# Where GpSimd issues the token gather in a fused attention and expert kernel

## The diff under test

On GpSimd the gather of unit i+2 moves from the end of turn i to a place behind the squares of tile i+1, still behind the wait for the transposes of unit i+1. The token numbers for it are copied at the beginning of the turn, after a wait for the gather before. The copy of the target rows' numbers moves behind the squares too. On VectorE the query-key bias of tile i+1 moves between the copy that merges the two blocks of scores and the reduction that takes their maxima.

```diff
-            def rms_norm(t, base):
-
+            def squares(t):
                 pool.wait_ge(s["qk_biased"], t + 1)
                 nc.gpsimd.tensor_tensor(sq, qkb[:, :], qkb[:, :], ALU.mult).then_inc(s["sq_ready"], 1)
+
+            def rms_norm(t, base):
                 wait("ss_ready", t + 1)
...
-            def gather(t, base):
-
-                step(nc.gpsimd.tensor_copy(toks[:, :], tok_of[:, bass.ds(t * US, US)]), base)
-                pool.sem_inc(s["pool_held"], 1)
+            def next_toks(t):
+                if not (isinstance(t, int) and t == 0):
+                    wait("xg_loaded", t * (16 * US))
+                nc.gpsimd.tensor_copy(toks[:, :], tok_of[:, bass.ds(t * US, US)]).then_inc(s["toks_ready"], 1)
+
+            def gather(t):
+                wait("toks_ready", t + 1)
                 for n in range(US):
                     nc.gpsimd.indirect_dma_start(
...
             def turn(i, base, ahead=2):
                 steps[0] = 0
+                if ahead >= 2:
+                    next_toks(i + 2)
+                keys_and_x(i)
+                if ahead >= 1:
+                    squares(i + 1)
                 next_places(i)
-                keys_and_x(i)
+                if ahead >= 2:
+                    wait("gT_ps", i + 2)
+                    gather(i + 2)
                 if ahead >= 1:
                     rms_norm(i + 1, base)
                 if ahead >= 2:
                     stage(i + 2)
                 expert_rows(i)
-                if ahead >= 2:
-                    wait("gT_ps", i + 2)
-                    gather(i + 2, base)
...
-            def maxima(t):
+            def merge_blocks(t):
                 dve.wait_ge(s["s_ps"], t + 1)
                 dve.sem_inc(s["dve_held"], 1)
-                blocks = S[:, :, :].rearrange("p j (u k) -> p (j u) k", k=P)
-                step(V.copy_predicated(blocks[:, :, 0:WIN], later[:, :].bitcast(I32).unsqueeze(1).to_broadcast([P, NU, WIN]),
-                                       blocks[:, :, WIN:P]), cur[0])
-                V.tensor_reduce(nmax[:, :], blocks[:, :, 0:WIN], AX.X, ALU.max,
-                                negate=True).then_inc(s["max_ready"], 1)
+                V.copy_predicated(blocks[:, :, 0:WIN], later[:, :].bitcast(I32).unsqueeze(1).to_broadcast([P, NU, WIN]),
+                                  blocks[:, :, WIN:P]).then_inc(s["merged"], 1)
+
+            def maxima(t):
+                dve.wait_ge(s["merged"], t + 1)
+                V.tensor_reduce(nmax[:, :], blocks[:, :, 0:WIN], AX.X, ALU.max, negate=True).then_inc(s["max_ready"], 1)
...
             def turn(e, i, last, ahead=2):
                 steps[0] = 0
+                merge_blocks(i)
+                if ahead >= 1:
+                    bias_qk(i + 1)
                 maxima(i)
-                if ahead >= 1:
-                    bias_qk(i + 1)
```

More of the change, by code:

```diff
@@ L200, in attention_and_experts @@
             gap_ready gap_exp wtop_ready xs_ready xT_ps xT_ready qk_ps qk_biased sq_ready ss_ready qw_ready
-            qkn_ready v_ps v_ready qkT_ps khalo_ready q_kept k_kept s_ps max_ready
+            qkn_ready v_ps v_ready qkT_ps khalo_ready q_kept k_kept s_ps merged max_ready
             exp_done pT_ps pT_low pT_high rlw_ready l_ps l_kept pv_ps at_ready aTh_ready aT_ready o_ps acc_done xres_loaded
             xres_ready xg_loaded gT_ps gTh_ready gT_ready h_ps h_evicted h_split y_ps y_evicted y_stored
-            y_free gathered0 gathered1 gathered2 gathered3 combined stored0 stored1 stored2
+            toks_ready y_free gathered0 gathered1 gathered2 gathered3 combined stored0 stored1 stored2
             stored3""".split()
@@ L423, in _ @@
             steps[0] = 0
-            gather(0, base0)
+            next_toks(0)
+            gather(0)
+            squares(0)
+            next_toks(1)
             rms_norm(0, base0)
             wait("gT_ps", 1)
-            gather(1, base0)
-            base0 += 4
+            gather(1)
+            base0 += 2
             def expert_rows(u):
@@ L457, in turn @@
                 expert_rows(i)
-                if ahead >= 2:
-                    wait("gT_ps", i + 2)
-                    gather(i + 2, base)
             turn(0, base0)
             with pool.Fori(1, NT - 2) as i:
-                turn(i, base0 + i * 3)
-            base0 += (NT - 2) * 3
+                turn(i, base0 + i * 2)
+            base0 += (NT - 2) * 2
             turn(NT - 2, base0, ahead=1)
@@ L796, in _ @@
             base += steps[0]
-            PER = 1 + 1 + 1 + 1 + 1
-            def maxima(t):
+            PER = 1 + 1 + 1 + 1
+            blocks = S[:, :, :].rearrange("p j (u k) -> p (j u) k", k=P)
+            def merge_blocks(t):
                 dve.wait_ge(s["s_ps"], t + 1)
                 dve.sem_inc(s["dve_held"], 1)
-                blocks = S[:, :, :].rearrange("p j (u k) -> p (j u) k", k=P)
-                step(V.copy_predicated(blocks[:, :, 0:WIN], later[:, :].bitcast(I32).unsqueeze(1).to_broadcast([P, NU, WIN]),
-                                       blocks[:, :, WIN:P]), cur[0])
-                V.tensor_reduce(nmax[:, :], blocks[:, :, 0:WIN], AX.X, ALU.max,
-                                negate=True).then_inc(s["max_ready"], 1)
+                V.copy_predicated(blocks[:, :, 0:WIN], later[:, :].bitcast(I32).unsqueeze(1).to_broadcast([P, NU, WIN]),
[3 more added lines that the diff above has]
+                V.tensor_reduce(nmax[:, :], blocks[:, :, 0:WIN], AX.X, ALU.max, negate=True).then_inc(s["max_ready"], 1)
             def expert_evicted(u):
@@ L855, in turn @@
                 steps[0] = 0
-                maxima(i)
+                merge_blocks(i)
                 if ahead >= 1:
                     bias_qk(i + 1)
+                maxima(i)
                 if last:
```

## What the kernel has to compute

```python
xn = _layernorm(x)
# attention
q = _rmsnorm((xn @ wq + bq) by head, qn_w); k = _rmsnorm((xn @ wk + bk) by head, kn_w)
v = (xn @ wv + bv) by head
scores = einsum('bhqd,bhkd->bhqk', q, k) / sqrt(D)
scores = where((col > row) | (row - col >= W), -inf, scores)
...
attn_out = (softmax(scores) @ v) @ wo + bo
# experts
topk_vals, topk_idx = top_k(xn @ Wr.T, 2); w = softmax(topk_vals)
sort_idx = argsort(topk_idx.reshape(-1)); rev = sort_idx // 2
chunks = xn[rev].reshape(8, S // 8, 256)
eo = einsum('ecf,efd->ecd', gelu(einsum('ecd,edf->ecf', chunks, W1)), W2)
ffn_out = zeros.at[rev].add(eo * sorted_w)
out = x + attn_out + ffn_out
```

## Where the time went without the edit

| | |
|---|---|
| time, median of 3 runs (lowest to highest) | 1528.26 us (1526.94 to 1533.6) |
| the profiled execution's own time / its span | 1517.97 us / 1516.2 us |
| PE busy / PEld busy | 1329.7 us (88%) / 1229.6 us (81%) |
| DVE / ACT / POOL busy | 1156.1 (76%) / 993.1 (66%) / 988.1 us (65%) |
| mean granted TensorE clock | 0.953 |
| chain that ended last, by engine | PE 34%, issue 26%, DVE 18%, DMA 11%, POOL 9% |

### Its profile

One profiled execution on the slowest core, in us unless ns is written; L12 is line 12 of the kernel. 1 busy time (PEld: TensorE's weight loads), 2 busy tenths in 40 slices (PEclk: granted clock), 3 DMA queues, 4 the chain that ended last, 5 costly groups with the idle time before them and its releaser, 6 DMA issues.

```text
span 1516.2 us, 42875 instructions
## 1 busy us (share of the span) xinstructions
PE 1329.7 (88%) x15407; PEld 1229.6 (81%) x15408; DVE 1156.1 (76%) x2075; ACT 993.1 (66%) x3191; POOL 988.1 (65%) x925
## 2 busy tenths in 40 slices
PE   6758999999999999899999999999999999999910
PEld 6637998899888998889889988888888989898900
DVE  7686777877778777777787777877687777777788
ACT  4546776777677776677676777667677767676610
POOL 6306777677777776777667776777766776677600
PEclk9868999999999999999999999999999999999965
DMA  9601001111110111101110002111111111111089
GB/s 299 216 17 47 29 31 56 63 35 35 62 53 27 35 35 62 55 28 31 62 62 31 29 30 86 35 35 35 55 52 35 35 62 48 32 35 35 29 307 365
DMA packets 68556, 102.66 MB, mean 68 GB/s; under 512 B 7592, under 2 KB 50096, under 8 KB 68528
## 3 DMA queue, kind: packets, MB, share of 16 engines
q1 hardware_dynamic: 47536, 60.33, 11.7%
q0 software_dynamic: 12288, 33.57, 7.0%
q10 hardware_dynamic: 8704, 8.39, 1.6%
HBM read 68.71 MB, written 33.55 MB: 67 GB/s over the span
## 4 chain that ended last, share of the span: by engine, by line
PE 34%; issue 26%; DVE 18%; DMA 11%; POOL 9%; POOLq 1%; DVEq 1%; SPq 1%; ACT 1%; ACTq 0%
PE ffn_ps L1083 12%; PE hidden_ps L1031 9%; DMA xy<-normed_rows,toks 7%; POOL expert_rows L434 4%; DMA out_dram<-raw 3%; DVE scores_ps L802 3%; PE scores_ps L1111 3%; DVE hl L728 2%; PE attn_ps L931 2%; PE scores_ps L1090 2%; POOL sq L396 2%; PE hidden_ps L1017 1%; DVE qkb L690 1%; DVE ss L694 1%; DVE scratch L755 1%
## 5 line engine op out<-in xcount | busy, mean ns | idle before, releaser
L399 POOL TENSOR_TENSOR rms<-rms,minus_half 128x32 f32<-128x32 f32 x64 | 349.3, 5458 | 5.3
L1031 PE MATMUL hidden_ps<-gTh,w1h 128*128 128x256 f32 x1024 | 309.3, 302 | 1.5 <-issue 1.5
L554 ACT ACTIVATE scratch<-scores_ps,nmax 128x64 f32<-128x64 f32 x1024 | 303.6, 355 | 8.9 <-DVE nmax L804 8.4
L1083 PE MATMUL ffn_ps<-w2h,hh 128*128 128x256 f32 x1024 | 294.8, 288 | 0.0
L1083 PE MATMUL ffn_ps<-w2h,hl 128*128 128x256 f32 x1024 | 288.9, 282 | 0.0
L1083 PE MATMUL ffn_ps<-w2l,hh 128*128 128x256 f32 x1024 | 288.8, 282 | 0.0
L1031 PE MATMUL hidden_ps<-gTl,w1h 128*128 128x256 f32 x1024 | 287.0, 280 | 0.0
L1031 PE MATMUL hidden_ps<-gTh,w1l 128*128 128x256 f32 x1024 | 286.5, 280 | 0.0
L530 ACT ACTIVATE hf<-hidden_ps 128x512 f32<-128x512 f32 x256 | 152.6, 596 | 170.7 <-PE hidden_ps L1031 163.6
L554 ACT ACTIVATION_READ_ACCUMULATOR scratch<-scores_ps,nmax 128x1 f32 x1024 | 254.6, 249 | 0.0
L1031 PEld LDWEIGHTS hidden_ps<-gTh,w1h 128*128 128x128 f32 x1024 | 193.7, 189 | 14.4 <-issue 14.4
(11 more groups left out here) (179 smaller groups left out, 3099.1 us busy)
## 6 DMA issues: line engine op xcount, KB each, us to landing
raw<-in_L_ffn_W_dram SPq DMA_DIRECT2D x32, 512.0 KB, 3.5
xn_all<-in_L_attn_x_dram SPq DMA_DIRECT2D x16, 512.0 KB, 8.8
normed_rows<-xn_all SPq DMA_DIRECT2D x16, 512.0 KB, 6.6
xres<-in_L_attn_x_dram SPq DMA_DIRECT2D x64, 128.0 KB
side<-expert_rows SPq DMA_DIRECT2D x16, 512.0 KB, 5.6
out_dram<-raw ACTq DMA_DIRECT2D x32, 256.0 KB, 6.0
hf<-expert_rows SPq DMA_DIRECT2D x8, 512.0 KB, 5.7
xy<-expert_rows SPq DMA_DIRECT2D x8, 512.0 KB, 5.8
```

The source lines that it names most:

```text
L399: step(nc.gpsimd.tensor_tensor(rms[:, :], rms[:, :], minus_half[:, :].to_broadcast([P, 2 * H]), ALU.pow), base)
L554: ex = nc.scalar.activation(e_sb[:, jj * DC + ag % DC, ag // DC, :], S[:, jj, ag * P:ag * P + WIN], ACT.Exp, bias=nmax[:, u:u + 1], accum_ ...
L1031: return MM(HB[:, q % 2, (f % 2) * UNIT:(f % 2 + 1) * UNIT], (w1h, w1l, w1h)[k][:, c, f * P:(f + 1) * P], (gTh, gTh, gTl)[k][:, c, :], sta ...
L1083: last = MM(FM[:, n * D:(n + 1) * D], h[:, c, rows], w[:, c, :], start=(c == 0 and k == 0), stop=(c == FCH - 1 and k == 2))
```

## On the chip

The kernel now needs 2.8% less time.

The changed kernel took 1481.63 us (median of 4 runs, 1478.82 to 1482.74) against 1527.6 us (4 runs, 1521.28 to 1533.6): a ratio of 0.9719, 95% interval 0.9681 to 0.9756. The medians differ by some 46 us; by the ratio it would be some 43. Ratios compare fast runs alone, and one of the seven runs of the kernel before in the last experiment was slow. The profiled executions took 1517.97 and 1478.82 us, with spans of 1516.2 and 1477.0 us, a difference of 39.2 us. The one of before is 9.6 us under its median, so the traces show a little less than the medians.

The account below looks back on a forecast made before the run. The prediction took TensorE as the busiest engine, held by the token gather where the change acts. Removed waits of 35.4 us less 4 gave about 31, so 1528 - 31 = 1497 us, between 1478 and 1515.

Parts of the forecast that it names:

- Removed waits: TensorE's row transposes waiting on the gather's DMA: 35.4 us to be had without the longest wait, ceiling 43.7 us.
- What a wait costs: TensorE's 33 waits for the gather, counted at their own length: 43.7 us in all, 8.3 in one.
- The price: GpSimd's chain of squares, root, scaling, copy of x: some 4 us off for turns in which the slack is exceeded.
- 31 us: Net gain of the whole kernel: 35.4 us of removed waits less 4 us for a late copy of x.
- The reason: On GpSimd, the gather issued roughly two thirds of a turn earlier lands long before the transposes; 35.4 us of waits go.
- The thin slack: Copy of x on GpSimd: 1.16 us spare before TensorE takes it; it ends 0.66 us later, leaving 0.5 us.
- The example: The turn shown: gather issued at 743.73 and 745.05, GpSimd's last work; chain runs through its 5.34 us DMA to 750.39.

Follow-up runs that it names:

- the last experiment: The changed kernel with gather back at the end of GpSimd's turn and bias behind the maxima, leaving early token numbers and later copy of places: 1489.6 us, ratio 0.9803.

## Afterwards

### Why the prediction was right in its range and only half right in its reason

The main cause: the experts' weights change every eighth turn, and in the kernel before the gather landed about 2 us too late in the 14 turns just ahead of the seven changes (the turns ahead) and just behind them (the first turns). Each time TensorE idled about 2 us for it, and in 8 cases it then ran some microseconds at 1.2 GHz. Ahead of a change two loads of weights ran beside the gather (with these held back it landed 2.8 us after its second issue instead of 4.6); in the first turns GpSimd issued it late. These turns took 22.86 and 21.21 us instead of 19.65 and 19.00: 22.5 + 15.5 = 38 us, of 40 that the loop gained in all (the turns with the change lost 6.0, all others gained 8.1). Most of this can be had by a part of the change that the prediction did not price. With the token numbers copied early, and gather and bias left where they were, the kernel took 1489.6 us, 36.5 us less than the kernel before timed beside it, and its loop 35.1 us less.

Point by point:

- Removed waits. The prediction took 43.7 us of waits for the gather, left out the one of 8.3 us at the beginning, and counted 35.4. Measured: 8.4 us is left, so 35.3 went. This step held.
- What a wait costs. The prediction counted idle time alone. The 8 waits that were followed by half the clock cost more: turns ahead of a change took 23.59 us with it (mean of 4) and 21.89 without (3), first turns 22.27 (4) and 19.81 (3), so about 4 x 1.7 + 4 x 2.46 = 16.6 us, less what longer waits in some of them make. This term was missing.
- The price. The prediction put down 4 us for the later copy of x and none for the later maxima. TensorE's wait for that copy rose from 4.6 to 13.3 us, nearly all in the turns with new weights, which became 0.86 us longer; its wait for the exponentials rose from 1.7 to 8.7 us, all in the first turns. Waits for the sums' reciprocals fell from 4.5 to 0.4 us. So the ledger of the traces is -35.3 - 16.6 - 4.1 + 8.7 + 7.0 = -40.3 us, against -40.0 measured in the loop. It closes so well partly by luck, as some of its terms lie in the same turns and overlap. The prediction's 31 us fell short because two terms were mis-sized: the clock was left out (about 16.6 us), and the price was 15.7 us and not 4. The two errors pull in opposite ways: with the price at 4 the other measured terms come to 52 us, or 1476, below the range. That the time stayed 3.6 us above its lower end is partly luck.
- The reason. The step that failed is "the change issues the same gather roughly a turn's two thirds earlier", taken as what makes the waits go. With the gather alone put back to the end of the turn, early token numbers and early bias kept, nothing is lost: 1477.41 us, though waits of 5.3 us come back. With the early gather and the early numbers but without the early bias, nothing is gained: 1528.95 us. What counted was to issue the gather some 1.0 us sooner against the moment when TensorE is ready for its rows. The early numbers do that by closing the gap of 1.01 us ahead of its issue to 0.30: the second issue then came 3.77 us ahead of that moment instead of 2.76 in the turns ahead, and 2.59 instead of 1.53 in the first turns (means of 7). In the turns ahead the gather still took 4.73 us to land (4.64 before), as the weight loads ran beside it, and the wait fell from 2.00 to 1.08 us; in the first turns it landed in 2.74 us instead of 3.61, and the wait fell from 2.20 to 0.26.
- The thin slack. The prediction let the gather's issues push the copy of x back, and the bias ahead of the maxima pay for it, with 0.5 us left. In ordinary turns of the changed kernel the root began 2.66 us after the squares (estimated: 2.8), and the copy ended 0.12 us later than before (estimated: 0.66; medians). With the bias put back behind the maxima the bill shows: TensorE waits 47.1 us for the copy, in 61 turns. This step held, with a little more slack than predicted.
- The example. The wait of the turn that the prediction drew on is one of the 14. In ordinary turns a wait for the gather was some 0.3 us, in nearly every second turn.

Left open: the medians differ by 46 us and the traces by 39. The number of waits that pull the clock down seems to vary from run to run. Of 17 runs of the kernel before, the four fastest (1514.62 to 1516.64 us) had a mean granted clock of 0.953 to 0.957, and the seven slowest (1526.46 to 1530.57) one of 0.944 to 0.948; the traced run, with 1517.97 us and 0.953, is near the fast end. Only that one was traced, so the number of such waits in the others is not shown. Nor is it shown why some waits of the same length pull the clock down and others do not.

### What to carry to other kernels

Split a wait's total by the turns it falls in before costing it: 33 waits of 43.7 us were one of 8.3 at the beginning, 14 of about 2 us around the changes of weights, and 18 of some 0.3. When a DMA is issued at the end of an engine's chain, first take out what stands directly ahead of the issue (here a copy of two numbers per partition and the wait for it, 0.7 us) before moving the issue itself into a place where it holds up the chain. And test the parts of a change by themselves: here the early gather without the early bias gained nothing, the early bias alone 16 us, and the early copy of the token numbers, which looked like bookkeeping, 30 to 36.

### What the runs showed of the hardware

- A wait of TensorE of about 2 us was enough to halve its clock for some microseconds in 8 of 14 turns: after 2.22 us of idling the granted clock over the next 4 us was 0.65. In all seven traces 24 turns have such a spell, and each of them has a wait of at least 1.84 us; other waits of up to 2.31 us were not followed by a drop.
- Two weight loads of 512 KB beside the gather lengthened the time from the start of the gather's second issue to its landing: 2.8 us with the loads held back, 4.6 to 5.5 us beside them (means of seven turns, in four kernels). Queued just ahead of the loads it was hardly faster: 5.51 us where the loads were issued 0.18 us ahead of it, 5.22 us where 0.11 us behind it, 5.16 us where 0.56 us behind it. In the one turn where they came 1.16 us behind it, it landed in 2.73 us.
